# Two transformer layers on one core: values of the first attention issued for two units together, with a fourth buffer of exponentials

**Profiler page.** The page is one execution under the profiler, slowest core; times in us unless marked ns, Lnnn a source line. Parts: engine busy times, 40 slices in busy tenths (PEclk is TensorE's granted clock), DMA queues, the critical chain, the costliest instruction groups (busy, mean ns, idle before and its releaser), DMA issues.

```text
span 775.3 us, 17172 instructions
## 1 busy us (share of the span) xinstructions
PE 641.5 (83%) x6872; PEld 300.9 (39%) x6872; DVE 561.4 (72%) x1346; ACT 453.4 (58%) x875; POOL 154.7 (20%) x204
## 2 busy tenths in 40 slices
PE   4578988999998999899999999679768998624990
PEld 2443322333333333333332332426624555513880
DVE  6889899898888888888978652557877688630333
ACT  2512565777777776677778888333267878203430
POOL 7711010101011120010110111300112004452451
PEclk9957999999999999999999999969888999555996
DMA  4556800000600003200000000500000001003006
GB/s 130 148 146 122 203 1 1 3 1 1 121 4 1 2 1 78 47 2 1 1 2 1 2 2 1 232 14 1 0 2 3 3 3 32 19 17 74 25 28 176
DMA packets 32532, 31.99 MB, mean 41 GB/s; under 512 B 5124, under 2 KB 28812, under 8 KB 32196
## 3 DMA queue, kind: packets, MB, share of 16 engines
q1 hardware_dynamic: 29836, 27.77, 14.2%
q0 software_dynamic: 1792, 2.54, 1.1%
q10 hardware_dynamic: 824, 0.59, 0.3%
HBM read 20.64 MB, written 11.12 MB: 41 GB/s over the span
## 4 chain that ended last, share of the span: by engine, by line
PE 55%; DVE 26%; ACT 8%; issue 4%; DMA 2%; SPq 2%; POOL 2%; POOLq 0%; DVEq 0%; ACTq 0%
PE ps L1361 52%; DVE tmax L1051 11%; DVE KS L1187 3%; ACT pT L806 3%; SPq L469 2%; ACT QS L783 2%; DVE stats L946 2%; DVE nrm L960 1%; POOL slot_in_dram L702 1%; PE ps L1457 1%; ACT KS L885 1%; ACT KS L884 1%; DVE mv L951 1%; DMA KS<-picked_dram 1%; PE ps L1450 1%
## 5 line engine op out<-in xcount | busy, mean ns | idle before, releaser
L1051 DVE TENSOR_REDUCE tmax<-ps 128x1 f32<-128x512 f32 (+3 forms) x640 | 348.3, 602 | 56.2 <-PE ps L1361 52.4
L806 ACT ACTIVATE pT<-ps 128x512 f32<-128x512 f32 (+3 forms) x640 | 289.3, 546 | 120.4 <-PE ps L1361 119.2
L1361 PE MATMUL ps<-KS,QS 64*128 64x512 bf16 (+3 forms) x640 | 158.9, 366 | 31.9 <-DVE tmax L1051 18.0
L1361 PE MATMUL ps<-QS,KS 64*128 64x512 bf16 (+3 forms) x1280 | 164.9, 349 | 1.2 <-ACT pT L806 0.5
L1361 PE MATMUL ps<-pT,Vg 128*32 128x512 f32 (+3 forms) x1280 | 150.5, 543 | 2.2 <-ACT shared L791 1.8
L680 POOL TENSOR_SCALAR_AFFINE_SELECT pT<-pT 128x512 f32<-128x512 f32 x64 | 40.6, 634 | 385.1 <-ACT pT L806 384.9
L1361 PEld LDWEIGHTS ps<-KS,QS 64*128 64x128 bf16 x640 | 48.1, 94 | 171.6 <-DVE tmax L1051 132.1
L1361 PEld LDWEIGHTS ps<-QS,KS 64*128 64x128 bf16 x1280 | 63.6, 95 | 49.2 <-ACT pT L806 19.1
L1361 PE MATMUL ps<-causal,ident 64*128 64x64 bf16 (+1 forms) x512 | 49.7, 213 | 0.0
L610 POOL TENSOR_TENSOR rstd<-ve,neghalf 128x4 f32<-128x4 f32 x20 | 20.4, 1022 | 134.3 <-DVE ve L955 134.3
L1187 DVE SCALAR_TENSOR_TENSOR KS<-ps,KS 128x1024 f32<-128x1024 f32 x32 | 38.9, 1216 | 8.2 <-ACT KS L885 8.2
(11 more groups left out here) (205 smaller groups left out, 668.3 us busy)
## 6 DMA issues: line engine op xcount, KB each, us to landing
QS<-in_L_ffn_w_dram SPq DMA_DIRECT2D x2, 2048.0 KB, 10.4
qk_parts_dram<-shared SPq DMA_DIRECT2D x24, 128.0 KB, 2.6
KS<-qk_parts_dram SPq DMA_DIRECT2D x12, 192.0 KB
picked_dram<-zeros SPq DMA_DIRECT2D x1, 2048.0 KB, 17.9
KS<-picked_dram SPq DMA_DIRECT2D x8, 256.0 KB, 4.3
slot_in_dram<-zeros SPq DMA_DIRECT2D x1, 1320.0 KB, 12.5
QS<-qk_parts_dram SPq DMA_DIRECT2D x20, 64.0 KB
QS<-qk_parts_dram SPq DMA_DIRECT2D x6, 192.0 KB
```

What stands on the lines that cost most here:

```text
L806: act.activation(pT[:, u % 3, j, off:CW], ps[:, n % HG, off:CW], ACT.Exp, scale=SCALE)\
L1051: dve.tensor_reduce(tmax[:, it % 2, HG * qi + 2 * pr + o, kc:kc + 1], ps[:, ring_bank(('piece', 2 * a + o)), 0:piece_width(a)], AX.X, ALU. ...
L1361: return pe.matmul(o, lhsT, rhs, start=start, stop=stop, skip_group_check=True)
```

**Starting point.**

| what | before |
|---|---|
| median of three runs | 779.61 us |
| the profiled execution | 777.0 us, span 775.3 us |
| TensorE matmuls busy | 641.5 us (83%) |
| VectorE busy | 561.4 us (72%) |
| ScalarE busy | 453.4 us (58%) |
| GpSimd busy | 154.7 us (20%) |
| scores and values of the first attention | about 130 to 490 us of the span |
| value matmuls (1280 records) | 150.5 us busy |
| exponentials (640) | 289.3 us busy, 120.4 us idle before them |
| maxima of pieces (640) | 348.3 us busy, 56.2 us idle before them |

**Reference program.**

```python
def _L0_attn_ref(x, WQ, WK, WV, WO):        # x is (1, 2048, 128)
    mask = jnp.where(jnp.triu(jnp.ones((S, S), dtype=bool), k=1), -jnp.inf, 0.0)
    Q, K, V = (heads(WQ), heads(WK), heads(WV))
    score = jnp.einsum('bhqd,bhkd->bhqk', Q, K) / jnp.sqrt(D_K) + mask
    score = jnp.exp(score - jnp.max(score, axis=-1, keepdims=True))
    score = score / jnp.sum(score, axis=-1, keepdims=True)
    out = jnp.einsum('bhqk,bhkd->bhqd', score, V)
    ...
```

**Modification.** The values of two units are issued one behind the other, at the end of every odd unit (values of u - 3 and u - 2); even units issue none. As the values of an even unit are now read a unit later, the exponentials get a fourth buffer. It lies in the first half of `hT`, which holds the input rows of the first projections and is not used between those and the second layer. ScalarE waits for the values of u - 4 where it waited for those of u - 3. The final lines of the loop (values of the last two units, one after the other) stay as they are.

```diff
         pT = sb("pT", [P, 3, HG, CW])
+        p_bufs = [pT[:, i, :, :] for i in range(3)] + [hT[:, 0, 1:1 + HG * CW].rearrange("p (h s) -> p h s", h=HG)]
...
-                pm = pT[:, u % 3, :, off:off + P]
+                pm = p_bufs[u % 4][:, :, off:off + P]
...
-                if u >= 3:
-                    act.wait_ge(pv_done, u - 2)
+                if u >= 4:
+                    act.wait_ge(pv_done, u - 3)
                 for j in range(HG):
                     n = HG * u + j
                     act.wait_ge(b_ready[j % 2], n // 2 + 1)
-                    act.activation(pT[:, u % 3, j, off:CW], ps[:, n % HG, off:CW], ACT.Exp, scale=SCALE)\
+                    act.activation(p_bufs[u % 4][:, j, off:CW], ps[:, n % HG, off:CW], ACT.Exp, scale=SCALE)\
                        .then_inc(b_exped, 1)
...
-                    ins = mm(ps[32 * j:32 * j + 32, 7, off:CW], Vg[:, g % 2, kb, j, :], pT[:, u % 3, j, off:CW],
+                    ins = mm(ps[32 * j:32 * j + 32, 7, off:CW], Vg[:, g % 2, kb, j, :], p_bufs[u % 4][:, j, off:CW],
                              kb == 0, kb == CT * c + CT - 1)
...
-                if u >= 2:
+                if u % 2 == 1 and u >= 3:
+                    values(u - 3)
                     values(u - 2)
```

**After the run.** Slower: a run takes 5.7% more time than it did.

| | before | after |
|---|---|---|
| median | 778.49 us (4 runs, 777.35 to 779.96) | 822.88 us (4 runs, 822.09 to 823.97) |
| ratio | | 1.0566, 95% interval 1.0544 to 1.0588 |
| span of the profiled execution | 775.3 us | 821.1 us |
| start of the first turned maxima to the last value matmul | 442.2 us | 483.9 us |
| features of the second attention, first to last | 97.2 us | 100.9 us |

The kernel is 44.4 us slower. Of the 45.8 us between the two spans, 41.7 lie in the first attention and 3.7 in the second.

The account below looks back on a forecast made before the run. The prediction took TensorE to set the pace, ScalarE close behind; after the change TensorE waits for ScalarE between even and odd scores. Net losses of 39 and 10 us gave 779.6 + 49 = 828 us, between 798 and 850.

Parts of the forecast that it names:

- the hole: First attention, even to odd scores: TensorE waits for ScalarE's exponentials until 2.81 us, with only 0.41 us of pieces between.
- Joining two groups of values saves about 0.26 us a pair, at most 21 us: Value matmuls in the first attention: fixed costs of joined groups are saved, about 0.26 us a pair over 80 pairs.
- TensorE stands still until the exponentials of the even unit are done: Between even and odd scores: TensorE idles until 2.81 us; a pair takes 5.51 us against 4.74, 0.77 more.
- With more pieces in a unit they fill more of the hole, 0.6 us as the mean: Mean loss 0.6 us for 64 pairs beginning with a 512-column unit, 39 us; about 0.6 for 16 diagonal pairs, 10 us.
- the 70 (49 net and 21 saved): First attention: 39 us lost on 64 pairs plus 10 on 16 diagonal pairs, net of at most 21 us saved.
- ScalarE stands close behind TensorE: First attention: TensorE sets the pace at 2.37 us a unit, 4.74 us for two, with ScalarE close behind.
- If the exponentials keep up, only the switches count and the time is about 761 us: Strongest opposite case: pieces fill the even-to-odd step, exponentials keep up, about 761 us; chance of faster 0.08.

**Why the prediction was right in size, and which step of it failed.**

- The forecast was 828 us (798 to 850), the measured time 822.9 us. Direction and size held, but the sum was put together from one cause, TensorE's wait for ScalarE between the scores of an even and of an odd unit (the hole), where the runs show two. That it came out so near is in part luck.
- The main cause, stated outright: issuing the values of two units in one block, and not the fourth buffer (alone it measured 779.15 us, 1.0009 of before), takes away the one block of work that covered two round trips at once, score bank to ScalarE and back, and ring bank to VectorE and back. Grouping cost 44.4 us with full work, 27.0 us with the exponentials cut to 128 columns, 32.9 us with the maxima cut to 128 columns, and 5.6 us with both cut. Cutting one takes off 17.4 or 11.5 us, cutting both 38.8, more than the two together: each round trip alone can hold TensorE for most of the time, and removing one uncovers the other.
- "Joining two groups of values saves about 0.26 us a pair, at most 21 us": held. Beyond their column time, the values and the switches around them cost 42.3 us before and 23.5 after, 18.8 us less. That a single group has a fixed cost of 0.14 us and that two in a row pay it once is seen in 1.86 us for two groups where singles took 0.99 each. The Trainium skill, page "TensorEngine Tiling (Array Packing)", section "Key Properties", says that changing the tiling mode drains TensorE. Scores here use half the rows and all columns, values all rows and a quarter of the columns, and the trace agrees with a gap at each change, 0.12 us ahead of the values and 0.14 us behind them.
- "TensorE stands still until the exponentials of the even unit are done": held where pieces are few. There the odd unit's last weights were released 2.80 us after the even scores started (forecast 2.81), and a pair took 5.51 us (forecast 5.51) where it took 4.74.
- "With more pieces in a unit they fill more of the hole, 0.6 us as the mean": this is the step that failed, in its mechanism and not in its size. From one even unit's scores to the next, the 64 pairs that begin with a 512-column unit took 0.53 us more on average (forecast 0.6), the others 0.58 (forecast about 0.6). Among pairs of two full units the loss was 0.63 us with six pieces or fewer and 0.38 us with eight or more, so pieces do fill the hole in part. But they are not free filling, as the step had it: VectorE must reduce each piece to its maxima before its bank, one of a ring of three, can be filled again. With the values gone from between an even and an odd unit, the pieces behind the one and ahead of the other stand in a row; the fourth waits until the first has been reduced, and during the double block of values VectorE runs dry (idle before its maxima 108.2 us instead of 56.2). Waits within the scores grew by 17.7 us over the kernel, not by the 70 (49 net and 21 saved) that the sum held, and waits at pieces, which had no term, grew by 40.7 us. The missing term nearly made up for the one that was too large; nothing in the forecast foresaw that.
- "ScalarE stands close behind TensorE": VectorE stood closer. In the kernel before, maxima cut to 128 columns took off 4.4% of the time (744.5 us) and exponentials cut to 128 columns 0.8% (772.5 us).
- "If the exponentials keep up, only the switches count and the time is about 761 us": wrong as a condition. With exponentials that kept up (0.8% of the chain of waits), grouping still lost 27.0 us, most of it in waits at the piece ring. The saving of 21 us would also give 758.6 and not 761 us.
- A further 3.7 us were not in the forecast at all: the features of the second attention took 100.9 us instead of 97.2, at a granted clock of 0.88 instead of 0.93, though nothing was changed there. In the sum of the profiled executions 41.7 + 3.7 us account for 45.4 of 45.8.
- No bank is free for a longer ring or a fifth score bank: all eight PSUM banks of the kernel's `ps` tensor are taken (four scores, three ring, one output). The Trainium skill, page "PSUM — Partial Sum Buffer", section "Specifications (TRN2)", gives eight banks per partition, and the kernel uses banks 0 to 7. A kernel with another division of the banks was not tried.

**What to carry to other kernels.**

Work that seems to cost a switch may be the cover of a round trip: before two blocks are joined, look what stands on both sides of the gap they leave, and ask of each shared bank how long it takes to come back (here 2.8 us for the last of four score banks; for a ring bank 1.39 us in the median, and 0.83 us with reductions of 128 columns) against how soon TensorE now returns to it. A buffer behind the consumer didn't help here, where the bank ahead of it is the scarce one. Filling a hole with other work counts only after that work's own ring has been costed in the new order: with all pieces of a pair in a row, often eight or more, the kernel took 936.5 us, 114 more than with half of them ahead of each unit's scores and half behind; part of that is a lower granted clock.

**What was not expected of the hardware.**

- The waits for a bank of the ring have a floor that isn't the reduction: in the grouped kernel with both parts cut, with 0.28 us reductions, a bank filled with 512 columns was never back sooner than 0.76 us after its matmul's start. 0.39 us is the matmul's own duration, and 0.06 us lies between the end of the reduction and the start of the next matmul. With full reductions, grouped, the shortest such wait was 1.16 us, the median 1.39, and the longest tenth took 1.84 us or more.
- The granted clock in a later, unchanged stage differed between kernels. Features of the second attention in grouped kernels, with full work and with both parts cut, took 100.9 and 100.8 us at 0.88; the kernel before and the one with the buffer alone took 97.2 and 97.3 us at 0.93. Yet grouped kernels with only one part cut took 97.2 and 97.3 us at 0.93 and 0.92. So it isn't grouping as such, and it doesn't follow the time at which the stage begins (606 and 524 us of the span at 0.88; 565 and 585 us at 0.93); what decides between the two was not found. The windows of this stage, before and after, in that order:

```profile
564.70:661.90 97.20, 80.78 (x2094) 45.52 (x2096) 75.20 (x199) 73.49 (x78) 19.14 (x18) 0.93 0.03 9
```

```profile
606.30:707.20 100.90, 85.47 (x2096) 47.59 (x2096) 75.36 (x199) 73.56 (x78) 19.18 (x18) 0.88 0.03 8
```

The columns are the stretch and its length, busy time of TensorE's matmuls, its weight loads, VectorE, ScalarE and GpSimd, then granted clock, DMA share and GB/s. VectorE and ScalarE work equally long in both; only TensorE's busy times and its clock differ.
